# Cross-attention with context projections: image values by a seven-product block form, projections in four phases

**Trace summary.** How to read it: one execution, slowest core, us unless ns; L and a number is a source line. 1 busy time by engine, 2 the same in 40 slices (tenths; PEclk the granted TensorE clock), 3 DMA queues, 4 the chain that set the end, 5 groups by cost and what they waited for, 6 DMA issues and landing times.

```text
span 2497.3 us, 37368 instructions
## 1 busy us (share of the span) xinstructions
PE 2464.5 (99%) x13125; PEld 1830.2 (73%) x13125; DVE 1596.6 (64%) x2961; ACT 1705.2 (68%) x3830; POOL 411.6 (16%) x567
## 2 busy tenths in 40 slices
PE   8999999999999999999999999999999999999998
PEld 7999999999999995466666666656666666666655
DVE  4131111111211248899999999999999999999993
ACT  3132212211212238999999999999999999999994
POOL 0000000000000013333133122222231231221310
PEclk9999999999999999999999999999999999999999
DMA  9473323323324257667677677667676666676761
GB/s 242 130 246 131 121 87 123 132 103 122 111 93 175 108 108 171 106 148 154 124 146 150 132 145 146 130 151 143 127 151 137 140 144 132 149 147 123 152 137 49
DMA packets 287618, 341.25 MB, mean 137 GB/s; under 512 B 89406, under 2 KB 181694, under 8 KB 287430
## 3 DMA queue, kind: packets, MB, share of 16 engines
q1 hardware_dynamic: 234032, 275.93, 49.7%
q10 hardware_dynamic: 53398, 62.93, 7.8%
HBM read 186.71 MB, written 83.89 MB: 108 GB/s over the span
## 4 chain that ended last, share of the span: by engine, by line
PE 93%; ACT 4%; issue 1%; DVE 1%; ACTq 1%; DMA 0%; SPq 0%
PE s_ps L1311 17%; PE st_ps L1284 16%; PE s_ps L429 13%; PE om_ps L463 12%; PE st_ps L449 12%; PE om_ps L481 11%; PE om_ps L504 10%; ACT s_ps L600 2%; ACT probs L592 1%; PE om_ps L1331 1%; ACTq L1099 1%; PE st_ps L1311 1%; PE s_ps L518 0%; PE st_ps L1260 0%; PE om_ps L1260 0%
## 5 line engine op out<-in xcount | busy, mean ns | idle before, releaser
L600 ACT ACTIVATE s_ps<-s_ps,negmax 128x427 f32<-128x427 f32 x1280 | 762.7, 602 | 25.3 <-DVE small L664 25.2
L655 DVE TENSOR_REDUCE negmax<-s_ps 128x2 f32<-128x854 f32 x640 | 667.1, 1042 | 79.5 <-PE s_ps L429 79.0
L592 ACT ACTIVATE probs<-st_ps 128x1024 f32<-128x1024 f32 x632 | 655.0, 1036 | 36.3 <-PE st_ps L449 31.3
L429 PE MATMUL s_ps<-kpack,qpack 96*128 96x512 f32 x1280 | 429.9, 417 | 7.2 <-ACT s_ps L600 4.3
L1311 PE MATMUL s_ps<-w_split,ctx_split 128*128 128x320 f32 (+2 forms) x2928 | 432.1, 309 | 1.9 <-DVE w_split L1192 1.9
L1284 PE MATMUL st_ps<-ctx_split,w_split 128*128 128x428 f32 (+2 forms) x2280 | 428.2, 348 | 4.6 <-DVE ctx_split L1192 4.6
L1311 PEld LDWEIGHTS s_ps<-w_split,ctx_split 128*128 128x128 f32 (+2 forms) x2928 | 429.9, 186 | 2.9 <-DVE w_split L1192 2.2
L1284 PEld LDWEIGHTS st_ps<-ctx_split,w_split 128*128 128x128 f32 x2280 | 409.8, 189 | 19.7 <-DVE ctx_split L1192 4.9
L449 PE MATMUL st_ps<-qpack,kpack 104*128 104x512 f32 x1264 | 408.9, 405 | 8.1 <-ACT probs L592 6.7
L429 PEld LDWEIGHTS s_ps<-kpack,qpack 96*128 96x128 f32 x1280 | 212.8, 189 | 252.8 <-ACT s_ps L600 220.8
L397 POOL TENSOR_TENSOR small<-small,negmax 128x616 f32<-128x616 f32 x160 | 196.1, 1226 | 1150.3 <-DVE negmax L672 1150.3
(11 more groups left out here) (76 smaller groups left out, 1526.4 us busy)
## 6 DMA issues: line engine op xcount, KB each, us to landing
kpack<-kT SPq DMA_DIRECT2D x240, 256.0 KB, 5.1
qpack<-q_out SPq DMA_DIRECT2D x240, 256.0 KB, 5.8
kT<-k_out ACTq DMA_DIRECT2D x160, 217.5 KB, 2.2
ctx_split_raw<-in_ctxT SPq DMA_DIRECT2D x128, 214.0 KB, 4.2
xs_raw<-in_xT SPq DMA_DIRECT2D x85, 256.0 KB, 4.7
out<-in_xT SPq DMA_DIRECT2D x75, 256.0 KB, 6.0
out_yT<-out SPq DMA_DIRECT2D x75, 256.0 KB, 3.4
v_ip_rows<-v_out ACTq DMA_DIRECT2D x48, 320.0 KB
```

What stands on the lines that cost most here:

```text
L429: last = nc.tensor.matmul(s_ps[:, n % 2, z, :], qpack[r][0:ROWS_S, j, t * P:(t + 1) * P], kpack[r][0:ROWS_S, j, :], start=True, stop=True)
L592: nc.scalar.activation(probs[:, at:at + 2, :], transposed(u, duo), ACT.Exp).then_inc(p_done, 1)
L600: last = nc.scalar.activation(s_ps[:, n % 2, z, SMALL:TOK], s_ps[:, n % 2, z, SMALL:TOK], ACT.Exp, bias=negmax[:, r, IP, j, t:t + 1], accu ...
L655: nc.vector.tensor_reduce(negmax[:, r, IP, j, t0:t0 + 2], s_ps[:, n % 2, :, SMALL:TOK], AX_X, ALU.max, negate=True).then_inc(s_max, 1)
```

**Starting point.**

| what | value |
|---|---|
| time, median of three runs | 2498.65 us (2498.43 to 2501.18) |
| span of the profiled execution | 2497.3 us |
| TensorE busy | 2464.5 us, 99% |
| ScalarE busy / VectorE busy | 1705.2 us, 68% / 1596.6 us, 64% |
| chain that ended last | TensorE 93%, ScalarE 4% |
| of it, lines 1311 (values) and 1284 (keys) | 17% + 1% and 16% |
| TensorE waits before 960 us, longest | 5.7, 4.6 and 1.9 us, all for splits by VectorE at the start |
| window 300 to 500 us | TensorE 200.00 busy, VectorE 34.27, ScalarE 40.94, DMA share 0.32, 114 GB/s |
| window 980 to 1200 us | TensorE 215.44 busy, VectorE 200.56, ScalarE 214.82, DMA share 0.68, 138 GB/s |
| granted TensorE clock | 1.00 in every stretch looked at up to 1200 us but 25 to 50 us (0.93) |

**Task.**

```python
q = _heads(hidden_states @ to_q_w)
h_txt = _sdpa(q, _heads(ehs_txt @ to_k_w), _heads(ehs_txt @ to_v_w))
h_obj = _sdpa(q, _heads(ehs_obj @ to_k_object_w), _heads(ehs_obj @ to_v_object_w))
h_oth = _sdpa(q, _heads(ehs_oth @ to_k_others_w), _heads(ehs_oth @ to_v_others_w))
h_ip = _sdpa(q, _heads(ehs_ip @ to_k_ip_w), _heads(ehs_ip @ to_v_ip_w))
out = _merge(h_txt) + _merge(h_obj) + _merge(h_oth) + _merge(h_ip)
return out @ to_out_w + to_out_b + residual
```

**Change tried.** The projections are put in four phases: keys of the four text runs; values of the text runs (in the order 2, 3, 0, 1, so the context of runs 0 and 1 is loaded and split a second time); values of the image and rest tokens; keys of the sixteen image runs. The small groups' products are placed between them.

The third phase takes two tiles of 128 tokens at a time (rest tokens: also of 88), 27 pairs. The channels of contraction are cut in two halves of 512 and the output channels in two halves of 320, and the two tiles are the other dimension of the 2x2 block. Seven products of 128 tokens x 512 x 320 (12 matmuls each) stand where eight stood. The weight operands' sums are made once, before the phase; each pair's token operands are four sums on VectorE, and seven operands are split. The results are joined by five additions on VectorE, two copies on ScalarE, and three products that accumulate onto a bank that holds an earlier product.

```diff
+OPS = 7
+A11, A12, S4, A22, S1, S2, S3 = range(OPS)
+B11, B21, B22, T4, T1, T2, T3 = range(OPS)
+PRODUCT_ORDER = (0, 5, 6, 4, 1, 3, 2)
+OP_PARTS = ((B11, B22), (B22, T4), (T4, OPS))
+V_TILES = 3
+TILE_PAIRS = V_TILES + BATCH // 2 * V_TILES
...
-        for run in range(RUNS - 1):
-            ORDER += [("k", run, m) for m in range(k_blocks(run))]
...
-            for r in (0, 1) if run == 1 else (run,):
-                ORDER += [("v", r, t) for t in range(len(tiles(r)))]
...
+    for run in range(TXT):
+        ORDER += [("k", run, m) for m in range(QC)]
+        ORDER += {1: [("s", 0, 0)], 2: [("s", 1, 0)], 3: [("t", 0, 0)]}.get(run, [])
+    for run in V_TXT:
+        ORDER += [("v", run, t) for t in range(len(tiles(run)))]
+    for g in range(TILE_PAIRS):
+        ORDER += [("g", g, n) for n in range(OPS)]
+    for run in range(TXT, RUNS):
+        ORDER += [("k", run, m) for m in range(QC)]
+        ORDER += {TXT + 1: [("s", 2, 0)], TXT + 2: [("s", 3, 0)]}.get(run, [])
...
+    for g in range(TILE_PAIRS - 1):
+        SUMS[("g", g, 0)] = ("o", g + 1)
+        for part in range(len(OP_PARTS)):
+            SPLITS.setdefault(("g", g, part), []).append(("o", g + 1, part))
...
+    def pair_bank(g, i):
+
+        n = {A11: 0, A12: 0, S2: 1, S1: 2, S4: 2, S3: 3, A22: 3}[i]
+        if g % 2 == 0:
+            return v_ps[0:pair_rows(g), n // 2, n % 2, 0:CH2]
+        return (k_ps if n < 2 else t_ps)[0:pair_rows(g), n % 2, 0:CH2]
+
+    def slot_free(engine, g):
+
+        if g < 2:
+            engine.wait_ge(v_acc, v_base[V_TXT[2 + g]] + len(tiles(V_TXT[2 + g])))
+        else:
+            engine.wait_ge(g_acc, OPS * (g - 1))
...
+        def token_sums(g):
+
+            rows, r = pair_rows(g), g % 2
+            b11, b21, b12, b22 = (pair[r][:, h, k, :, 0:rows] for h in range(2) for k in range(2))
+            t1, t2, t3, t4 = (ops_raw[r][:, LO, i, :, 0:rows] for i in (T1, T2, T3, T4))
+            dve.wait_ge(pair_in[r], 32 * (g // 2 + 1))
+            slot_free(dve, g)
+            nc.vector.tensor_tensor(t1, b12, b11, ALU.subtract).then_inc(t_sum, 1)
+            nc.vector.tensor_tensor(t3, b22, b12, ALU.subtract).then_inc(t_sum, 1)
+            dve.wait_ge(t_sum, 4 * g + 1)
+            nc.vector.tensor_tensor(t2, b22, t1, ALU.subtract).then_inc(t_sum, 1)
+            dve.wait_ge(t_sum, 4 * g + 3)
+            nc.vector.tensor_tensor(t4, b21, t2, ALU.subtract).then_inc(t_sum, 1)
+            dve.wait_ge(t_sum, 4 * g + 4)
...
+        def keep_pair(g, n):
+
+            rows, r = pair_rows(g), g % 2
+            u2, u3 = u2_part[0:rows, :], u3_part[0:rows, :]
+            if n in (1, 2, 3, 5, 6):
+                dve.wait_ge(g_acc, OPS * g + n + 1)
...
+                nc.vector.tensor_tensor(u2, pair_bank(g, S2), x_part[0:rows, :], ALU.add).then_inc(g_add, 1)
...
+                nc.vector.tensor_tensor(u3, pair_bank(g, S3), u2, ALU.add).then_inc(g_add, 1)
...
+                nc.vector.tensor_tensor(v_out[0:rows, r, 1, CH2:CH], pair_bank(g, S1), u3, ALU.add).then_inc(g_add, 1)
...
+                nc.vector.tensor_tensor(v_out[0:rows, r, 0, CH2:CH], pair_bank(g, A22), u2, ALU.add).then_inc(g_add, 1)
...
+                nc.vector.tensor_tensor(v_out[0:rows, r, 1, 0:CH2], pair_bank(g, S4), u2, ALU.add).then_inc(g_add, 1)
...
+        def product(g, n):
+
+            i, r, rows = PRODUCT_ORDER[n], g % 2, pair_rows(g)
...
+            if n in (0, 1):
+                pe.wait_ge(piece_lo, split_upto(("o", g, 0 if n == 0 else 2)))
+            if i == A12:
+                pe.wait_ge(g_first, g + 1)
+            elif i == A22:
+                pe.wait_ge(g_add, 5 * g + 2)
+            elif i == S4:
+                pe.wait_ge(g_add, 5 * g + 3)
+            adds = i in (A12, A22, S4)
+            for q in range(CC2):
+                for z, (px, pw) in enumerate(PASSES):
+                    last = nc.tensor.matmul(pair_bank(g, i), ops[r][:, px, i, q, 0:rows], w_ops[:, pw, i, q, :],
+                                            start=not adds and q == 0 and z == 0,
+                                            stop=q == CC2 - 1 and z == len(PASSES) - 1, skip_group_check=adds)
+            last.then_inc(g_acc, 1)
```

More of the change, by code:

```diff
@@ L38 @@
 IPN = TOK - SMALL + 1
[L39 to L42, removed]
+REST_B = BATCH // 2
+REST_N = REST_B * REST
 TXT_BATCHES = ((0, 5), (5, 10), (10, 13), (13, 16))
 TXT_ROWS = ((0, 384), (384, 768), (768, 1024), (1024, 1232))
-LAST_TXT = 3
-S_AFTER = {1: 0, 2: 1, 4: 2, 5: 3}
+TXT = len(TXT_BATCHES)
+V_TXT = (2, 3, 0, 1)
+RUNS = TXT + BATCH
 S_COLS = CH // 2
@@ L362, in rest @@
             sp.wait_ge(y_last, 16 * QC)
-        return SyncOps(load_rows, pack_keys, pack_queries, first_keys, first_values, rest)
+        return SyncOps(load_rows, pack_keys, pack_queries, first_values, first_lse, rest)
     def pool_ops(pool):
@@ new lines, in project_context @@
+    assert in_c_small + size(CC, 2 * N_SM) + size(CH) + size(P) <= end
+    ops0, ops0_raw = both("tok_ops0", [P, 2, OPS, CC2, P], in_c0)
+    ops1, ops1_raw = both("tok_ops1", [P, 2, OPS, CC2, P], in_c1)
+    ops, ops_raw = (ops0, ops1), (ops0_raw, ops1_raw)
+    pair_size = size(2, 2, CC2, P)
+    in_pair0, in_pair1 = in_c0 + ops_size, in_c1 + ops_size
+    pair = [at("tok_pair0", [P, 2, 2, CC2, P], F32, in_pair0), at("tok_pair1", [P, 2, 2, CC2, P], F32, in_pair1)]
+    in_parts = in_pair0 + pair_size
@@ new lines, in project_context @@
+    cs_in = sem("cs_in")
+    eye_in = sem("eye_in")
+    wq_in = [sem(f"wq_in{n}") for n in range(QC)]
+    x_in = [sem(f"x_first{n}") for n in range(QC)]
+    piece_hi, piece_lo = sem("piece_hi"), sem("piece_lo")
+    a_sum, t_sum = sem("a_sum"), sem("t_sum")
+    k_acc, k_hi, k_lo, k_fill = sem("k_acc"), sem("k_hi"), sem("k_lo"), sem("k_fill")
+    v_acc, v_sb = sem("v_acc"), sem("v_sb")
+    g_acc, g_first, g_add, g_whole = sem("g_acc"), sem("g_first"), sem("g_add"), sem("g_whole")
+    s_acc, s_sb = sem("s_acc"), sem("s_sb")
@@ new lines, in project_context, with txt_tokens @@
+    t_done, ks_hi, ks_lo = sem("t_done"), sem("ks_hi"), sem("ks_lo")
+    k_stored = [sem(f"k_stored{r}") for r in range(KR)]
+    v_stored = [sem(f"v_stored{r}") for r in range(2)]
+    sv_stored = sem("sv_stored")
+    def txt_tokens(run):
+        (b0, b1), (v0, v1) = TXT_BATCHES[run], TXT_ROWS[run]
+        first, last = min(b0 * N_TXT, v0), max(b1 * N_TXT, v1)
+        return first - first % 2, last + last % 2
+    K_LOAD = list(range(TXT)) + [TXT + 2 + b for b in range(BATCH)]
+    V_LOAD = {2: 2, 3: 3, 0: TXT, 1: TXT + 1}
@@ new lines, in project_context, with buffer, landed, is_txt @@
+    LOAD_RUN = list(range(TXT)) + [0, 1] + list(range(TXT, RUNS))
+    def buffer(load):
+        return load % 2 if load < TXT + 2 else (load + 1) % 2
+    def landed(load):
+        return 16 * sum(buffer(n) == buffer(load) for n in range(load + 1))
+    def is_txt(run):
+        return run < TXT
+    def width(run):
+        if is_txt(run):
+            first, last = txt_tokens(run)
+            return last - first
+        return IPN
+    def k_from(run):
+        if not is_txt(run):
+            return 1
+        return TXT_BATCHES[run][0] * N_TXT - txt_tokens(run)[0]
@@ new lines, in k_width, with k_cols, tiles @@
+    def k_width(run):
+        if not is_txt(run):
+            return IPN
+        n = (TXT_BATCHES[run][1] - TXT_BATCHES[run][0]) * N_TXT
+        return n + k_from(run) % 2 + (n + k_from(run)) % 2
+    def k_cols(run):
+        if not is_txt(run):
+            return SM, 1, IPN - 1
+        return 0, k_from(run) % 2, (TXT_BATCHES[run][1] - TXT_BATCHES[run][0]) * N_TXT
+    def tiles(run):
+        v0, v1 = TXT_ROWS[run]
+        return [(a + v0 - txt_tokens(run)[0], n) for a, n in v_tiles(v1 - v0)]
@@ new lines, in k_base, with tile_pair, pair_rows @@
+    def k_base(run):
+        return run * QC
+    v_base, v_all = {}, 0
+    for run in V_TXT:
+        v_base[run] = v_all
+        v_all += len(tiles(run))
+    def tile_pair(g):
+        if g < V_TILES:
+            rows = min(P, REST_N - g * P)
+            return [(d["ctxT_rest"], h * REST_N + g * P, rows) for h in range(2)]
+        p, t = divmod(g - V_TILES, V_TILES)
+        return [(d["ctxT"][2 * p + h], P * (t + 1), P) for h in range(2)]
+    def pair_rows(g):
+        return tile_pair(g)[0][2]
@@ new lines, in project_context, with spread @@
+    for run in V_TXT:
+        ORDER += [("v", run, t) for t in range(len(tiles(run)))]
[4 more added lines that the diff above has]
+        ORDER += {TXT + 1: [("s", 2, 0)], TXT + 2: [("s", 3, 0)]}.get(run, [])
+    SPLITS, SUMS = {}, {}
+    def spread(kind, which, first, counts):
+        at, n = ORDER.index(first), 0
+        for i, count in enumerate(counts):
+            SPLITS.setdefault(ORDER[at + i], []).extend((kind, which, n + z) for z in range(count))
+            n += count
@@ new lines, in project_context @@
+    SPLITS[ORDER[0]] = [(kind, which, n) for n in range(CC) for kind, which in (("w", "k_txt"), ("c", 0))]
```

(213 more changed lines are left out.)

801 lines of the change are left out of this document (325 added, 476 removed).

**Outcome.** The edit saved 1.6% of the run time.

The kernel after took 2457.93 us (2456.19 to 2462.65, four runs) where the kernel before, on the same chip, took 2498.54 (2497.76 to 2501.18): a ratio of 0.9837, 95% interval 0.9823 to 0.9851, or 40.6 us less. Run again later, beside other kernels, it gave 0.9832 (0.9817 to 0.9846).

The account below looks back on a forecast made before the run. It took TensorE, 99% busy, to bound the kernel where the change acts. Its terms, 2498.7 - 48 + 8 + 15 + 6, gave 2480 us; it predicted 2479 us, range 2460 to 2499.

Parts of the forecast that it names:

- The gain itself: Image and rest values: 2,592 matmuls become 2,268, taking 324 x 147.5 ns = 48 us off the chain that ends last.
- Element work hidden under TensorE: Per pair, 9.3 us of VectorE sums, splits and additions were to fit in total under 12.4 us of TensorE matmuls.
- VectorE's order of work: Within each pair, sums, splits and additions run in order; 0.3 us lost per pair, 8 us in all.
- the stated way to a slower kernel: VectorE's serial chain sets the pair's pace, 14.5 us instead of 12.4: 57 us lost, 2529 us; slower given 0.08.
- The start: First 75 us: 16 MB must land before the fourth run's text keys, wanted near 62 us, got near 80; 15 us lost.
- The end of the projections: The step from pairs to keys and the crowded last two key runs together add about 6 us.

**Why the prediction missed, and where it was right.**

**The gain itself: right, and the main cause.** The forecast took 324 matmuls off the chain at 147.5 ns each, 48 us. The seven-product phase lasted 332.6 us; with the same four phases and plain products it lasted 380.2 us, 47.6 more. With nothing but an eighth product of 12 matmuls added to every pair, all element work kept, the kernel went from 0.9837 to 1.0026 of the time before (each against the kernel before on the same chip), 47.3 us. The kernel is faster because TensorE, which ran without a gap in this phase before and after, has 324 fewer matmuls.

**Element work hidden under TensorE: right in total, its price mis-sized.** The forecast put 8 us of stalls on VectorE's order of work: it had the addition that frees the third product's bank end 8.9 us into a pair, where the sixth product wants it at 8.7 (five products at its own 147.5 ns are 8.85). It ended at 8.08 us, and the product was due at 8.80; no product of the 27 pairs waited, so the 8 us were nothing. Passes overlap by some 0.09 us where no wait stands between them (a 512-column sum lasts 0.68 us, the next starts after 0.60), and the first sum began 0.61 us into the pair with the rest following at once. The mechanism is real: with one more 0.72 us pass in the chain, the pair lost 0.16 us, and with three more it lost 1.62 us, which took the whole gain (ratio 1.0003). So the stated way to a slower kernel, a pair paced by VectorE's chain, begins when that chain grows by more than 0.56 us a pair. The forecast's 14.5 us for such a pair came with no working; three more sums gave 13.94.

**The start: the step that failed most.** The forecast lost 15 us there, with this argument: 16 MB must land before the fourth text run's keys, TensorE wants them near 62 us and gets them near 80 (18 us, of which it booked 15 without a reason). The second half was good: the first queue's loads took 69.7% of the DMA engines for 75 us, and the split of that context ended at 78.2 us. The first half was wrong. TensorE came there only at 83.2 us, since two products of the small groups (4.5 us each) stand in between, the first text run ends at 29.7 us, and 8.0 us are lost to another wait: ScalarE was held for 5.3 and 5.7 us in issuing pairs of text key stores, and kept keys late. Had TensorE not waited those 8.0 us, it would by this timeline have come to the fourth run at 75.2 us and waited 3.0 us for its context (an estimate, with all else as it was): the late keys hid a part of the late context. Against before, image work began 2.3 us later instead of 15.

That 2.3 us is the start at its best. The profiled execution was the fastest of the four, with a granted clock of 1.00 in every window of 25 us up to 100 us. In the traces of five later runs with the same text key stores (this kernel again, with one and three more sums, with the eighth product and with plain values, on two chips) the waits for kept keys were 7.8 to 13.8 us, the granted clock was 0.86 to 0.93 in two of the three windows from 25 to 100 us, and image work began 169.0 to 176.5 us into the span. So against the one trace of before, which had 0.93 in one of these windows, the cost is 2 to 11 us and not a fixed number, and still less than 15; the four phases with plain products, 0.24% to 0.55% slower than before, show it as a time.

**The end of the projections: right in kind, small.** Forecast as 6 us for the step to the keys and for the crowded last two key runs. The step lost nothing, the phases after the start 1.0 us in all, and the attention behind them took 1.6 us more.

Together the forecast charged 29 us against the 48; 4.9 were due in the profiled run. The gain was right in mechanism and size. Of the charges, the start's failed in its mechanism, since the late load never held TensorE, and the one for VectorE's order in its size. With the start at 2.3 us the sum would have been 2467 us, inside the range; with the stalls at nothing as well it is 2459, below the range's low end of 2460, which left no room for both.

**What to carry to other kernels.**

When an engine has no idle time in a stage, an estimate from its own rows (count times measured pitch) is worth more than every other term, and what is added to idle engines should be charged by the chain in order, against the moment the busy engine wants the result: here 8.08 against 8.80 us. Before charging a late load, walk the busy engine through everything in front of its use, waits included. A margin of 0.56 us in a 12.3 us period holds, but three small passes more cost the whole change.

**What the runs showed of the hardware that was not expected.**

ScalarE was held for microseconds by issuing stores. Kernel after, DMA issues of ScalarE near 30 us, two stores of text keys in each of the lines:

```profile
28.85 0.98 ACTq L1204 DMA_DIRECT2D kT<-k_out  x2
...
33.96 5.31 ACTq L1204 DMA_DIRECT2D kT<-k_out  x2
...
39.38 0.49 ACT L1190 ACTIVATE k_out<-st_ps 128x385 fp32r<-128x385 f32 x1 [4.95 <-issue]
39.40 5.67 ACTq L1204 DMA_DIRECT2D kT<-k_out  x2
```

Two issues took 0.98 us at 28.85 us, and 5.31 and 5.67 us after six and eight such stores (rows of 77 tokens, 308 bytes) had gone out, which by the median land 10.2 us after their issue. The kernel before shows the same, so its trace could have told it; ScalarE's waits there from 0 to 75 us (in total, times, longest):

```profile
ACT w_split L1074 <- issue: 9.3, 4, 3.1
ACT k_out L1085 <- issue: 5.5, 1, 5.5
```

There TensorE did not wait for kept keys. It had just lost 4.6 us to a split and came to the second text run at 33.39 us instead of 29.65, which fits, but was not tried by itself. The section of the Trainium skill named above also says that issuing on several engines saves only sequencer time, usually small relative to the DMA; here that time was not small, and the measurement decides.

Taking the stores off ScalarE made the kernel 13.5 us slower all the same, as the loads on the other queue were then held in issue, one for 8.70 us, and a context was issued 17 us later. That the held ScalarE had been a brake on the stores which let the loads through fits this, but no run shows it by itself.
